# Local attention: the mask's two products stand ahead of the turns of the weights

### What does this kernel compute?

```python
q, k, v = split(shift_token(x) @ wqkv)
q, k = l2norm(q) * qs, l2norm(k) * ksc
q, k = rotary_xpos(q, k)
# each window of 64 queries sees its own 64 keys and the 64 before
sim = einsum('bhwid,bhwjd->bhwij', bq * 8, bk)
sim = where((i < j) | (i > j + WINDOW) | (j == -1), -max, sim)
o = einsum('bhwij,bhwjd->bhwid', softmax(sim), bv)
x = x + o @ wo
```

### Which lines change?

In TensorE's step the wait for the exponentials and the mask's two matmuls move from behind the transposes of the weights to ahead of them. Ahead of the score products the wait for `qkT_kept` stays, and a no-operation that increments the semaphore `act_settled` is added (`settle`).

```diff
@@ -1535,6 +1535,13 @@
                             mm = pe.matmul(PS[:, 7, 0:C], oT[:, c, :], wo[:, l, c, :], start=(c == 0),
                                            stop=(c == PAIRS - 1))
                         mm.then_inc(wo_done, 1)
+                    if scores:
+
+                        wait(pe, wexp_done, H2 * j)
+                        for k in range(2):
+                            pe.matmul(PS[:, 3 + k, :].rearrange("p (c t) -> p c t", c=PAIRS), identb[:],
+                                      mask[:, (i - 1) % TB, :].unsqueeze(1).broadcast_to([P, PAIRS, P]),
+                                      start=True, stop=False)
                     if output:
                         pe.wait_ge(pn_ready, 2 * m + 2)
                         if scores:
@@ -1545,11 +1552,7 @@
                         mm.then_inc(pT_done, 1)
                     if scores:
                         pe.wait_ge(qkT_kept, j + 1)
-                        wait(pe, wexp_done, H2 * j)
-                        for k in range(2):
-                            pe.matmul(PS[:, 3 + k, :].rearrange("p (c t) -> p c t", c=PAIRS), identb[:],
-                                      mask[:, (i - 1) % TB, :].unsqueeze(1).broadcast_to([P, PAIRS, P]),
-                                      start=True, stop=False)
+                        settle(pe)
                         q0 = WINDOW + (KSLOTS + w % 2) * P
                         for c in range(PAIRS):
                             for x in range(2):
```

### Where does the old version spend its time?

How to read it: one execution, slowest core, us unless ns; L and a number is a source line. 1 busy time by engine, 2 the same in 40 slices (tenths; PEclk the granted TensorE clock), 3 DMA queues, 4 the chain that set the end, 5 groups by cost and what they waited for, 6 DMA issues and landing times.

```text
span 2100.7 us, 43580 instructions
## 1 busy us (share of the span) xinstructions
PE 1803.0 (86%) x13432; PEld 954.8 (45%) x13432; DVE 1529.7 (73%) x2895; ACT 1302.1 (62%) x3248; POOL 916.2 (44%) x903
## 2 busy tenths in 40 slices
PE   5899999999999997779948869999879599899793
PEld 2122222222222226678825536666556366666561
DVE  3888888887889945545558558888846388888466
ACT  2587787877878884345536557777733577776431
POOL 3422000000000003777566368998801388899212
PEclk8899999999999997799969989999989799999897
DMA  4444332322233213222120211111100011111000
GB/s 113 99 99 107 65 65 68 73 55 57 61 69 71 51 32 113 74 73 75 57 65 24 90 23 27 30 26 29 31 1 0 10 32 25 30 30 26 11 0 40
DMA packets 116281, 106.54 MB, mean 51 GB/s; under 512 B 19552, under 2 KB 89312, under 8 KB 115616
## 3 DMA queue, kind: packets, MB, share of 16 engines
q1 hardware_dynamic: 111520, 95.12, 19.8%
q0 software_dynamic: 4608, 9.48, 1.3%
HBM read 43.63 MB, written 44.01 MB: 42 GB/s over the span
## 4 chain that ended last, share of the span: by engine, by line
PE 52%; POOL 15%; DVE 12%; issue 10%; ACT 8%; DMA 1%; SPq 1%; DVEq 0%; POOLq 0%; ACTq 0%
PE PS L1287 11%; PE PS L1300 10%; PE PS L1261 6%; POOL rqk L885 4%; POOL qkr L891 4%; DVE mx L1647 3%; PE PS L1609 3%; PE PS L1423 3%; POOL qkr L897 2%; POOL xbuf L801 2%; ACT pbuf L1151 2%; PE PS L1617 2%; PE PS L1431 2%; PE PS L1468 2%; PE PS L1544 2%
## 5 line engine op out<-in xcount | busy, mean ns | idle before, releaser
L1647 DVE TENSOR_REDUCE mx<-PS 128x2 f32<-128x1024 f32 x512 | 603.2, 1221 | 109.7 <-PE PS L1261 107.7
L946 ACT ACTIVATE probs<-PS 128x512 f32<-128x512 f32 x1024 | 550.5, 597 | 166.2 <-PE PS L1287 161.3
L1287 PE MATMUL PS<-qst,kst 75*128 75x512 bf16 (+1 forms) x1024 | 315.6, 389 | 17.2 <-issue 10.9
L729 POOL CAST mparts<-mneg 128x16 bf16<-128x16 f32 x32 | 6.3, 196 | 642.7 <-DVE mneg L1651 642.7
L1300 PE MATMUL PS<-probs,vaug 128*32 128x512 f32 x2048 | 275.3, 610 | 0.1
L1151 ACT ACTIVATE pbuf<-PS,nb 128x128 f32<-128x128 f32 x512 | 183.1, 388 | 66.6 <-DVE nb L1949 66.6
L885 POOL TENSOR_TENSOR rqk<-rin,neghalf 128x16 f32<-128x16 f32 x64 | 208.1, 3251 | 5.3
L1521 PE MATMUL PS<-wl,hs 128*128 128x512 f32 x384 | 188.5, 628 | 9.0 <-DVE prod L1937 5.0
L1261 PE MATMUL PS<-kst,qst 64*128 64x512 bf16 x1024 | 167.3, 393 | 24.9 <-DMA kst<-parts_dram 9.5
L1287 PEld LDWEIGHTS PS<-qst,kst 75*128 75x128 bf16 (+1 forms) x1024 | 66.9, 98 | 263.2 <-ACT probs L946 226.5
L897 POOL TENSOR_TENSOR qkr<-qkr,rqk 128x512 f32<-128x512 f32 x128 | 156.2, 1240 | 11.4 <-POOL qkr L891 11.4
(11 more groups left out here) (253 smaller groups left out, 3365.6 us busy)
## 6 DMA issues: line engine op xcount, KB each, us to landing
xbuf<-zeros SPq DMA_DIRECT2D x48, 516.0 KB, 7.6
veven<-vodd SPq DMA_DIRECT2D x129, 128.0 KB, 2.3
qst<-parts_dram SPq DMA_DIRECT2D x288, 32.0 KB
kst<-parts_dram SPq DMA_DIRECT2D x288, 32.0 KB
xt<-xbuf SPq DMA_DIRECT2D x80, 64.5 KB, 1.8
parts_dram<-parts SPq DMA_DIRECT2D x6, 768.0 KB, 5.1
wpk<-in_moe_w SPq DMA_DIRECT2D x16, 256.0 KB, 4.7
yg<-ybuf SPq DMA_DIRECT2D x16, 256.0 KB, 3.2
```

Of the source, the lines that this page charges most:

```text
L946: act.activation(probs[:, s % 2, h, :], PS[:, score_bank(u, s, h), :], ACT.Exp).then_inc(exp_done, 1)
L1287: pe.matmul(PS[:, score_bank(u, s, h), :], kst[rows, u, h, kt * P:(kt + 1) * P], qst[rows, u, h, 512 * half:512 * half + 512], start=True, ...
L1647: dve.tensor_reduce(mx[:, half, k % 2, h:h + 2, k % 8 // 2], PS[:, bank:bank + 2, :], AX.X, ALU.max, negate=True).then_inc(ring_used, 1)
```

### How fast was the old version?

| | before |
|---|---|
| median of 3 runs | 2102.64 us (2098.29 to 2105.67) |
| profiled execution | 2102.57 us, span 2100.7 us |
| PE busy | 1803.0 us (86%) |
| DVE busy | 1529.7 us (73%) |
| ACT busy | 1302.1 us (62%) |
| POOL busy | 916.2 us (44%) |

### What was expected?

It took the attention layers' chain through GpSimd and, once in two tiles, TensorE as the bound. 32 passes x 0.31 us = 9.9 us, less 2 us for the no-operation, left about 8 us: 2095 us, 8 in 10 between 2086 and 2105.

### What happened to the run time?

Change in run time: -0.61%.

The changed kernel takes 2089.60 us (median of 6 runs, 2088.09 to 2092.70); the kernel before, run beside it, takes 2103.38 us (6 runs, 2098.29 to 2105.67). The ratio is 0.9939, with a 95% interval from 0.9924 to 0.9953: faster by 0.6%, or 13.8 us. The profiled execution took 2089.18 us, with a span of 2087.3 us against 2100.7 us.

A forecast was written before the change was run, and what follows sets the result against it.

The forecast's parts named there:

- GpSimd waits for the squares' sums and so a shorter chain pays: Attention layers: GpSimd sat idle 0.69 us until the squares were summed, leaving room for a shorter chain to pay.
- 0.31 us of 0.43 would hide and the turns start 0.12 us later: TensorE ahead of the transposes: the mask's 0.43 us fills 0.31 us idle; transposes start about 0.12 us later, scores 0.31 us earlier.
- the scores' start passes on in full to GpSimd: After the scores: maxima, exponentials, squares and GpSimd's next power move up with them by 0.31 us, less than GpSimd's 0.69 us wait.
- the copy of the turned weights comes 0.12 us later but is off the chain: Copy of the transposed softmax weights: some 0.12 us later, but off the chain, so without cost in the sum.
- a change to another chain as a way to end level: Attention pass may go over to the chain of rotated products on VectorE; time level, within 0.3% given chance 0.35.
- the chain passes through the scores once in two tiles: Attention layers: the chain passes TensorE once in two tiles, so two layers of 32 tiles make 32 passes, 9.9 us.
- the no-operation costs 2 us: Added semaphore signal ahead of the scores: a hundredth or a tenth of a microsecond per pass, estimated as 2 us in all.
- The strongest way to the other side: No-operation holds TensorE until transposes drain, mask delays transposes and later work, 0.15 us in each of 64 tiles: 2112 us; slower 0.12.

### Why was the prediction right, and where its sizes were off?

The forecast was 2095 us in a range from 2086 to 2105 us, faster by 8 us; measured were 2089.60 us, faster by 13.8 us. The path was right, and the size came out near by luck: several terms were off and partly cancel.

The main cause, shown: in the attention steps the mask's two products stood on the path between the turns of the softmax weights (their transposes) and the scores, and that path ends in the moment when GpSimd may begin its next tile. Moved ahead of the turns they run while TensorE waits for ScalarE's copy of queries and keys. The scores start 0.43 us earlier in each tile, the squares' sums and GpSimd's next start 0.30 us earlier, a tile in the middle of a layer takes 9.177 us for 9.335 us, and GpSimd's waits for the sums fall from 81.6 to 69.2 us. With the products given in both places the kernel took 2100.86 us beside 2101.10 us for the kernel before: the gain was gone, though the new pair was still there. With one pair more in the old place it took 16.7 us more.

- That GpSimd waits for the squares' sums and so a shorter chain pays: right. The drop of its waits, 12.4 us, is nearly the whole gain.
- That 0.31 us of 0.43 would hide and the turns start 0.12 us later: wrong, all of it hides. The turns start 1.23 us after the copy's start in both kernels, and without the mask's products at all the kernel took 2090.09 us, no less than with them in the new place. The idle time of 0.31 us had been read off the profile as the size of the gap. But the profile shows the end of a group of products later than the point at which the next group can start: a pair of the mask's products is shown as 0.59 us and takes 0.43 us of TensorE when more work follows it, as two pairs in the new place showed by starts 0.43 us apart. The gap is 0.31 + 0.16 = 0.47 us wide in three tiles of four and wider in the fourth; with two pairs in it the turns came 0.39 us later in those three, 0.33 us as a mean. By the Trainium skill, "TensorE: Matmul & The Clock Gate", section "Back-to-back issue gap", an isolated product of N columns takes N / 2.4 + 2.5 ns until the next can go at the full clock, which is 216 ns for 512 columns and 0.43 us for two; the trace agrees, with 0.43 us at a granted clock of 1.00. The same section has about 131 ns for such a product in a sustained stream; here four in a row kept to 0.43 us a pair.
- That the scores' start passes on in full to GpSimd: not so. Of 0.43 us, 0.41 us came through to the squares and 0.30 us to GpSimd. The two squares now take 1.35 us instead of 1.10 us from the first's start to the second's end, as the second waits for the keys' projection, which moved by only 0.16 us. This miss and the last one nearly cancel, by luck: 0.31 us a pass was forecast, and 0.30 us arrived.
- That the copy of the turned weights comes 0.12 us later but is off the chain: wrong in both. It did not move, and because it did not, it came onto the chain. Before, the products with the values followed the scores directly; now they wait for this copy, and behind them the projection and the squares. That is where the saving stops at 0.30 us. The forecast did name a change to another chain as a way to end level, but took it for that of the rotated products on VectorE.
- That the chain passes through the scores once in two tiles: right. With one more pair in the old place GpSimd's start came 0.48 us later and a tile took 0.24 us longer; over the kernel it cost 16.7 us, and two more pairs 35.7 us. Once in every tile would have cost 27 us a pair. For the change itself a tile fell by 0.158 us for 0.30 us on the pass, about half.
- That the no-operation costs 2 us: wrong. The term came from no row. Alone in the old order the no-operation gave 2100.41 us beside 2101.10 us, ratio 0.9998, with 1.43 us from turns to scores with and without it. The strongest way to the other side, in which it holds TensorE up and the turns come later, to 2112 us, is out with it.

The sum was 32 x 0.31 - 2 = 8 us. In its place the traces show 62 x 0.158 = 9.8 us in the steady part, nothing for the no-operation, and 2.6 us at the layers' first and last tiles, for which the forecast had no term.

Part of that last term goes with the clock at the start of a layer. The first turns of the first layer, before and then after:

```profile
1243.22 1.90 PE L1544 MATMUL PS<-ident,pbuf 128*128 128x128 f32 x8 [1.20 <-ACT qkT L1169]
```

```profile
1244.24 1.06 PE L1551 MATMUL PS<-ident,pbuf 128*128 128x128 f32 x8 [0.78 <-ACT qkT L1169]
```

From 1243.20 to 1247.30 us the granted clock of before was 0.58 as a mean, between the levels of 1.2 and 2.4 GHz (0.50 from 1244.20 to 1246.30 us, which is 1.2 GHz); in the changed kernel it was 1.00 there. Ahead of these turns TensorE had idled 0.79 us, run four transposes and idled 1.20 us again; in the changed kernel the mask's products stand between, and 0.78 us are left. Behind it GpSimd's wait for the sums before its fourth tile, 2.46 us before, is 0.09 us.

This goes with the order, as far as one profiled execution each can show it. In the old order, with the no-operation alone, the first turns took 1.93 and 1.94 us in the two layers, as in the kernel before (1.90 and 1.94 us); with one and two pairs more in the old place they took 1.38 to 1.94 us. With products in the new place (the changed kernel, a pair in both places, two pairs) they took 1.06 us in five of six layers and 1.63 us in the second layer of the changed kernel, where that wait was 1.92 us for 2.42 us. With a pair in both places each layer was 1.1 to 1.2 us shorter than before, though its tiles in the middle were not; in the kernel's time of 2100.86 us this is lost in the scatter. Why the low stretch falls where it does was not isolated: without any mask TensorE idled 1.61 us ahead of the same turns, and they took 1.07 us.

### What carries over to other kernels?

An operation that needs nothing of what the engine is waiting for belongs in front of the wait, not behind it: ask of each product in a chain which operand it truly waits for. To see how much fits into a gap, take starts and not the idle time shown: here the profile showed the end of a group of products 0.16 us late. Where two chains interleave as here, a saving on one step counted about once in two tiles, and only until the next path through the same step, here that of the turned weights and the projection, came to end last. So before forecasting a saving, ask which other path did not move.

### What did the runs show that had not been expected?

VectorE's division of the weights (128x512, two SBUF operands) took 0.69 us in most places and up to 1.57 us where it began just behind the start of one of GpSimd's scalings (L897). The costliest groups of before and of after (busy, mean ns of one | idle time before):

```profile
L1958 DVE TENSOR_TENSOR pbuf<-pbuf,rrec 128x512 f32<-128x512 f32 x128 | 114.8, 897 | 4.4
```

```profile
L1961 DVE TENSOR_TENSOR pbuf<-pbuf,rrec 128x512 f32<-128x512 f32 x128 | 102.6, 801 | 4.4
```

Nothing in the change touches it, and yet it fell by 12.2 us in all, because less of it now lies beside the scaling: in the changed kernel one that started at 1459.69 us, 0.45 us ahead of the scaling, took 0.82 us; in the kernel before one that started at 1464.28 us, 0.08 us behind it, took 1.51 us. In the trace of before, 48 of the 128 divisions began while a scaling ran, and each of them ended 0.55 us after that scaling's end, however long it still had to run: with 1.03, 0.75 and 0.30 us of it left they took 1.57, 1.30 and 0.85 us. In the kernel before 48 divisions took over 0.75 us, in the changed kernel 32.

The Trainium skill, "GPSIMD Engine Reference", section "1. Specifications", says that GpSimd shares its SBUF interfaces with VectorE and names VectorE instructions with two SBUF inputs as a case of contention; the trace is in line with that. How much of the gain, if any, came by this way was not isolated. TensorE's turns waited for a division for 4.8 us in all before and for 2.4 us after.
